# Loading the first C rows and the convolution weights in the previous image's tail, and moving the strided convolution and the gate products to other scan units

### What does this kernel compute?

```python
x, z = jnp.split(_conv1x1(input_f, in_w, in_b), 2, axis=1)   # 256 channels each, 32 x 32
f1 = _conv1x1(x, c1_w, c1_b)
f2 = _conv2s2(f1, c2_w, c2_b)      # strided convolution k = 0 of the kernel: 16 x 16
f3 = _conv2s2(f2, c3_w, c3_b)      # k = 1: 8 x 8
# scans of f1, f2, f3 in both directions, for each of 16 states n:
h = h * exp(delta * A) + delta * B[n] * x
y += C[n] * h                      # then + D * x, layer norm, sum of the levels
out = _conv1x1(y1 * jax.nn.silu(z), out_w, out_b)             # z is the gate
x = x + out
t = t + attention(ln(t)); t = t + ffn(ln(t))
```

### What was edited?

The first three C rows and C2 are loaded by the head, after its softplus and ahead of the output stores; C3 is loaded at the start of the image's own stage. The 32 convolution steps go from units 3 to 6 and 8 to 11 to units 0 to 2 and 5 to 6, the gate products from units 8 to 11, 20 to 23 and 29 to 34 to units 5 to 12 and 20 to 26, with their copies out of PSUM. The head's second step product goes to banks 0 and 1, and ScalarE's first steps come in unit 0. The output stores have a semaphore for each tile. The diff is cut; the declarations of semaphores, two waits on output tiles ahead of ScalarE's squares and GpSimd's first product, and unchanged lines are left out.

```diff
-CONV_AFTER = {_u: CONV_STEPS[4 * _u - 12:4 * _u - 8] for _u in range(3, 7)}
-CONV_AFTER |= {_u: CONV_STEPS[4 * _u - 16:4 * _u - 12] for _u in range(8, 12)}
-
-
-GATE_BANK = (2, 3, 2, 3)
-GATE_AFTER = ((8, 9, 10, 11), (20, 21, 22, 23), (29, 30, 31, 32), (31, 32, 33, 34))
-GATE_KEPT = (12, 24, 33, 35)
+CONV_AFTER = {0: CONV_STEPS[0:6], 1: CONV_STEPS[6:12], 2: CONV_STEPS[12:16], 5: CONV_STEPS[16:24], 6: CONV_STEPS[24:32]}
+
+
+GATE_BANK = (2, 3, 3, 2)
+GATE_AFTER = ((5, 6, 7, 8), (9, 10, 11, 12), (20, 21, 22, 23), (24, 25, 26, 26))
+GATE_KEPT = (9, 13, 24, 27)
...
-                pe.wait_ge(*s["step_act"](2))
-            mm = spread_dt(pe, 1, half, DT_BANK + j, 0, BANK, BANK * j)
+                pe.wait_ge(*s["rest_dve"](1))
+                pe.wait_ge(*s["xc_act"](1))
+            mm = spread_dt(pe, 1, half, (DT_BANK, 0)[half] + j, 0, BANK, BANK * j)
...
+        def first_loads(sp, s):
+
+            store_c(sp, s["xc_act"](1), s["c_out"], 0, 0, L1)
+            sp.wait_ge(*s["c_out"](16))
+            sp.wait_ge(*s["sp_dve"](5))
+            for j in range(3):
+                c_row(sp, j, s[f"c_in_{j}"])
+            sp.dma_start(C2, t["c2"]).then_inc(s["c2_in"].sem, 16)
...
-                        if j >= 3:
-                            sp.wait_ge(*weighed(LAST_UNIT[j - 3] + 1))
-                        row = j % N_STATE + N_STATE * (j // (2 * N_STATE)) if j < 4 * N_STATE else j - 2 * N_STATE
-                        sp.dma_start(CB[:, j % 3, :], t["c_rows"][L1 * row:L1 * row + L1].unsqueeze(0).broadcast_to((P, L1))).then_inc(c_in[j % 3].sem, 16)
-
-                    if r:
-                        sp.wait_ge(*head["sp_dve"].before())
-                    for j in range(N_LOADS):
+                        sp.wait_ge(*weighed(LAST_UNIT[j - 3] + 1))
+                        c_row(sp, j, c_in[j % 3])
+
+                    sp.dma_start(C3, t["c3"]).then_inc(c3_in.sem, 16)
+                    for j in range(3, N_LOADS):
                         load_c(j)
-                        if j == 2:
-                            sp.dma_start(C2, t["c2"]).then_inc(c23_in.sem, 16)
-                            sp.dma_start(C3, t["c3"]).then_inc(c23_in.sem, 16)
-                        elif j == N_STATE + 1:
+                        if j == N_STATE + 1:
...
-                    store_c(sp, head["xc_act"](1), head["c_out"], 0, 0, L1)
+                    first_loads(sp, head)
                     for ct, done in ((0, 1), (2, 2), (1, 3), (3, 4)):
                         sp.wait_ge(*fin_pool(done))
-                        sp.dma_start(t["y"][TURN * turn + r].rearrange("(j p two) l -> two j p l", p=P, two=2)[ct // 2, ct % 2], T[:, ct, :]).then_inc(stored.sem, 16)
-                    sp.wait_ge(*head["c_out"](16))
+                        sp.dma_start(t["y"][TURN * turn + r].rearrange("(j p two) l -> two j p l", p=P, two=2)[ct // 2, ct % 2], T[:, ct, :]).then_inc(stored[ct].sem, 16)
                     if r == TURN - 1:
-                        sp.wait_ge(*stored(16 * CT))
+                        for name in ("c_in_0", "c_in_1", "c_in_2", "c2_in"):
+                            sp.wait_ge(*head[name](16))
+                        for ct in range(CT):
+                            sp.wait_ge(*stored[ct](16))
...
-                                pe.wait_ge(*c23_in(32))
-                                pe.wait_ge(*step_act(2))
+                                if r:
+                                    pe.wait_ge(*head["c2_in"].before())
+                                    pe.wait_ge(*head["step_act"].before())
                             else:
+                                pe.wait_ge(*c3_in(16))
                                 pe.wait_ge(*conv_act(2))
...
-                                elif k == 0 and r:
-                                    pe.wait_ge(*head["rest_dve"].before())
-                                    pe.wait_ge(*head["xc_act"].before())
+                                elif k == 0:
+                                    pe.wait_ge(*step_act(2))
...
                             pe.wait_ge(*step_act(6))
-                            pe.wait_ge(*z_act(3))
                         elif m == 4:
                             pe.wait_ge(*step_act(14))
                         if m:
@@ -880,8 +891,6 @@
                         pe.wait_ge(*cen_sq(m + 1))
                         if m:
                             pe.wait_ge(*rstd_act(2 * m - 1))
-                        else:
-                            pe.wait_ge(*z_act(4))
...
-                                        pe.wait_ge(*(step_act((4, 6, 6)[n - 1]) if n else conv_act(2)))
+                                        pe.wait_ge(*(conv_act(2), conv_act(4), step_act(4), rest_dve(2))[n])
+                                        if n == 3:
+                                            pe.wait_ge(*dts_act(3))
                                     gate_conv(n, GATE_BANK[n], (ct,))
                         if u == 13:
                             pe.wait_ge(*conv_act(4))
-                            pe.wait_ge(*z_act(1))
+                            pe.wait_ge(*z_act(2))
...
-                            pe.wait_ge(*z_act(2))
+                            pe.wait_ge(*z_act(4))
...
-                            act.wait_ge(*stored.before())
+                            act.wait_ge(*stored[0].before())
                         if i == 3:
                             act.wait_ge(*scanned(STEP_AT[N_STATE]))
                         if i < 4:
-                            step(psum[:, BANK * DT_BANK:BANK * DT_BANK + L1], DELTA[i], 0, L1, *ITEMS[i][:2])
+                            bank = (None, 0, DT_BANK, DT_BANK)[i]
+                            step(psum[:, BANK * bank:BANK * bank + L1], DELTA[i], 0, L1, *ITEMS[i][:2])
...
-                        if u == 2:
+                        if u == 0:
                             steps(1)
+                        elif u == 2:
                             exponential(1)
                         elif u == 3:
                             quad(1, 0)
                         elif u == 5:
                             quad(1, 1)
-                        elif u == 7:
+                        elif u == 4:
                             keep_conv(0, 0)
                             keep_conv(0, 1)
-                            quad(1, 2)
-                        elif u == 12:
+                        elif u == 7:
                             keep_conv(1, 0)
                             keep_conv(1, 1)
+                            quad(1, 2)
...
-                        pool.wait_ge(*c_in[j % 3](16 * (j // 3) + 16))
+                        if j >= 3:
+                            pool.wait_ge(*c_in[j % 3](16 * (j // 3)))
+                        elif r:
+                            pool.wait_ge(*head[f"c_in_{j}"].before())
```

More of the change, by code:

```diff
@@ L100 @@
 HEAD_RAISES = {"conv_pe": 4, "conv_act": 4, "xp_pe": 2, "dts_act": 2, "hi_act": 1, "xc_act": 1, "low_act": 2, "rest_dve": 1, "low_done": 1,
-               "dt_pe": 2, "step_act": 2, "exp_act": 1, "quad_act": 3, "sp_dve": 5, "c_out": 16}
+               "dt_pe": 2, "step_act": 2, "exp_act": 1, "quad_act": 3, "sp_dve": 5, "c_out": 16,
+               "c2_in": 16, "c_in_0": 16, "c_in_1": 16, "c_in_2": 16}
 LEAD = 0.01414102567721349
@@ L342, in build @@
         x_in = signal("x_in", 32)
-        c23_in = signal("c23_in", 32)
+        c3_in = signal("c3_in", 16)
         proj_in = signal("proj_in", 16)
         w2_in = signal("w2_in", 16)
-        stored = signal("stored", 16 * CT)
+        stored = [signal(f"stored_{ct}", 16) for ct in range(CT)]
         gn_next = {name: signal(f"gn_{name}", n) for name, n in GN_RAISES.items()}
@@ L365, in build @@
         c_out = signal("c_out", 16 * 3)
-        c_in = [signal(f"c_in_{i}", 16 * len(range(i, N_LOADS, 3))) for i in range(3)]
+        c_in = [signal(f"c_in_{i}", 16 * len(range(i + 3, N_LOADS, 3))) for i in range(3)]
         b_rows = signal("b_rows", N_STEPS)
@@ L571, in vector_head @@
             nc.vector.tensor_tensor(SPL[64:96, spl], SPLR[64:96, cs], SPLT[64:96, cs], ALU.subtract).then_inc(s["low_done"].sem, 1)
+        def c_row(sp, j, done):
+            row = j % N_STATE + N_STATE * (j // (2 * N_STATE)) if j < 4 * N_STATE else j - 2 * N_STATE
+            sp.dma_start(CB[:, j % 3, :], t["c_rows"][L1 * row:L1 * row + L1].unsqueeze(0).broadcast_to((P, L1))).then_inc(done.sem, 16)
[6 more added lines that the diff above has]
+            sp.dma_start(C2, t["c2"]).then_inc(s["c2_in"].sem, 16)
         def store_c(sp, made, out, at, col, n):
@@ L634, in _ @@
                 sp.wait_ge(setup_pe, SETUP_PE + 1)
-                store_c(sp, first["xc_act"](1), first["c_out"], 0, 0, L1)
-                sp.wait_ge(*first["c_out"](16))
+                first_loads(sp, first)
+                for name in ("c_in_0", "c_in_1", "c_in_2", "c2_in"):
+                    sp.wait_ge(*first[name](16))
             @block.tensor
@@ L1233, in quad @@
```

(4 more changed lines are left out.)

### What does the profiler show before the change?

The page is one execution under the profiler, slowest core; times in us unless marked ns, Lnnn a source line. Parts: engine busy times, 40 slices in busy tenths (PEclk is TensorE's granted clock), DMA queues, the critical chain, the costliest instruction groups (busy, mean ns, idle before and its releaser), DMA issues. The chain is left out here.

```text
span 6071.3 us, 51854 instructions
## 1 busy us (share of the span) xinstructions
PE 5471.7 (90%) x17808; PEld 2532.4 (42%) x17808; DVE 4449.1 (73%) x5825; ACT 2546.8 (42%) x3390; POOL 3231.5 (53%) x1508
## 2 busy tenths in 40 slices
PE   7889998899988999889988899888998889988899
PEld 3343443434434444344433444334443344443444
DVE  4986669766697666967679675896758957599674
ACT  3633345333453334533345343553435524355243
POOL 2854448444583545835458253683527725378252
PEclk8999999999999999999999999999999999999999
DMA  4410024100341003400033000330004300043001
GB/s 164 143 63 1 19 107 143 49 1 28 108 145 35 0 28 119 142 28 1 28 126 138 26 1 28 139 133 18 1 29 153 128 7 1 36 159 115 7 1 42
DMA packets 101734, 400.57 MB, mean 66 GB/s; under 512 B 11480, under 2 KB 12528, under 8 KB 96896
## 3 DMA queue, kind: packets, MB, share of 16 engines
q1 hardware_dynamic: 101472, 397.26, 18.3%
HBM read 379.16 MB, written 18.06 MB: 65 GB/s over the span
## 5 line engine op out<-in xcount | busy, mean ns | idle before, releaser
L1834 POOL TENSOR_TENSOR arena<-arena 128x1024 f32<-128x1024 f32 x448 | 1079.4, 2409 | 1158.4 <-ACT arena L1439 1105.2
L1797 POOL TENSOR_TENSOR arena<-arena 128x1024 f32<-128x1024 f32 x512 | 1206.0, 2359 | 446.9 <-DVE arena L1504 218.7
L1504 DVE TENSOR_TENSOR_SCAN arena<-arena,ps 128x512 f32<-128x512 f32 x1024 | 1270.5, 1241 | 5.6 <-POOL arena L1797 3.3
L853 PE MATMUL ps<-arena,ident 128*128 128x512 f32 x2048 | 995.1, 605 | 33.3 <-POOL arena L1797 33.3
L1255 ACT ACTIVATE arena<-arena,vecs 128x1024 f32<-128x1024 f32 x512 | 586.5, 1147 | 738.8 <-DVE arena L1504 635.4
L1439 ACT ACTIVATE arena<-ps 128x1024 f32<-128x1024 f32 x512 | 519.7, 1025 | 666.5 <-PE ps L1036 648.6
L1663 DVE TENSOR_REDUCE maxima<-ps 128x1 f32<-128x1024 f32 x512 | 607.7, 1221 | 247.1 <-PE ps L1013 242.4
L1034 PE MATMUL ps<-qk_parts 128*128 128x512 f32 x2048 | 621.9, 426 | 24.9 <-DVE arena L1676 14.8
L827 PE MATMUL ps<-scans,sel 96*128 96x512 bf16 x1024 | 359.9, 394 | 294.7 <-DVE arena L1504 275.5
L1484 DVE TENSOR_TENSOR ps<-scans,ps 128x512 f32<-128x512 f32 x768 | 519.4, 677 | 71.1 <-PE ps L827 64.1
L853 PEld LDWEIGHTS ps<-arena,ident 128*128 128x128 f32 x2048 | 391.6, 194 | 360.6 <-issue 260.2
(11 more groups left out here) (183 smaller groups left out, 7750.2 us busy)
## 6 DMA issues: line engine op xcount, KB each, us to landing
arena<-c_rows SPq DMA_DIRECT2D x552, 512.0 KB, 3.6
arena<-in_x SPq DMA_DIRECT2D x34, 1024.0 KB, 7.9
arena<-in_fc SPq DMA_DIRECT2D x8, 2048.0 KB, 12.5
out<-arena SPq DMA_DIRECT2D x32, 512.0 KB, 2.7
arena<-in_proj SPq DMA_DIRECT2D x9, 1024.0 KB, 4.8
scans<-in_c SPq DMA_DIRECT2D x8, 1024.0 KB, 8.5
arena<-in_c SPq DMA_DIRECT2D x8, 1024.0 KB, 10.5
scans<-in_fc SPq DMA_DIRECT2D x1, 4096.0 KB, 18.3
```

The costliest lines, as they stand in the source:

```text
L853: mm = pe.matmul(out, ident[:], HC[u % 3][:, BANK * k:BANK * k + BANK], start=False, stop=n == N_STATE - 1)
L1504: ins = nc.vector.tensor_tensor_scan(h[:, cs][:, w], DECAY[u % 2][:, cs][:, w], ring(t)[:, w], start, ALU.mult, ALU.add)
L1797: ins = nc.gpsimd.tensor_tensor(HC[u % 3], H[:, u % 3, :], CB[:, j % 3, :], ALU.mult)
L1834: nc.gpsimd.tensor_tensor(sums, PR[:, 0, :] if kt == 1 else sums, PR[:, i % 4, :], ALU.add).then_inc(den_pool.sem, 1)
```

### How long did it take before?

| what | us |
|---|---|
| measured time, median of 3 (lowest, highest) | 6076.16 (6072.97, 6078.51) |
| the profiled execution's own time | 6077.53 |
| span of its trace | 6071.3 |
| TensorE matmul busy | 5471.7 (90%) |
| VectorE busy | 4449.1 (73%) |
| ScalarE busy | 2546.8 (42%) |
| GpSimd busy | 3231.5 (53%) |

### Faster or slower?

New time over old: 0.9953, so close to no change.

The kernel after takes 6046.36 us (median of 5 runs, 6041.48 to 6049.33) against 6076.16 us before (5 runs, 6071.37 to 6078.51): a ratio of 0.9953, 95% interval 0.9938 to 0.9967. The profiled execution took 6045.86 us; its span, from the core's first instruction to its last, is 6044.0 us, 27.3 us less than before. Part of the gain lies outside the span: in every run of the kernel after the time is 1.6 to 1.9 us longer than the span, in those of the kernel before 4.2 to 6.2 us (medians 1.8 and 5.2). No run shows what takes this time.

The account below looks back on a forecast made before the run. VectorE was taken to set the scan stage's pace, 3.48 us a unit. Net 4.2 + 1.6 - 1.0 - 1.5 + 0.5 = about 3.8 us an image, 27 us over seven, plus a little: 6046 us, 8 in 10 between 6028 and 6063.

Parts of the forecast that it names:

- the turn between the two loop passes: Where the first loop pass gives way to the second: a little more gain than the 27 us of seven images.
- The main cause: Image start: C rows issued after the output stores delay GpSimd 5.47 us, then TensorE; VectorE idles 0.60 and 3.64 us.
- How much of it comes back: Image start: early C rows return about 4.2 us an image; unit 2's sums and convolution add about 1 us wait.
- The clock: Units 0 to 2: convolution there may also keep TensorE's clock up, granted 0.83 in the following stretch; no time given.
- Convolution out of units 3 to 6: Units 3 to 6: moving convolution away saves VectorE 4 x 0.4 = 1.6 us an image.
- The dense units 5 and 6: Small steps plus gate pieces need about 4.7 us against 3.5, costing 1.5 us beyond what units 8 to 11 lose.
- The gates: Moved gates ending ahead of unit 27 give back a few tenths, entered as 0.5 us an image.
- the first image "gains nothing": Setup and first image: its loads now hold up the end of the setup, so gain is zero; seven images gain.
- 3.8 us an image: Net at each image's start: 4.2 + 1.6 - 1.0 - 1.5 + 0.5 us, 27 us over seven images.

### Why was the prediction right in its total, and which steps of it missed?

The forecast was 6046 us, between 6028 and 6063; 6046.36 us were measured. That the two agree within half a microsecond is luck. In the traces, the scan stages (first to last scan of an image) of images 2 to 8 gained 37.7 us, where 27 us were forecast, and about 3 us more at the turn between the two loop passes. The first image and the setup lost 7.0 us that the sum had at nothing, the time between the stages grew by 3.4 us, and about 3 us of the measured gain lie outside the core's span (time beyond the span: median 5.2 us before, 1.8 after).

- **The main cause, right.** The forecast said that the first C rows, issued only behind the output stores, held up GpSimd, then TensorE, then VectorE. With only those three loads put early, the kernel took 6050.97 us against 6073.42 us before in the same comparison. With the whole change made but the rows late again, it took 6079.8 us (ratio 1.0008, 0.9998 to 1.0017). The late C rows are the main cause: early, they bring 22.4 us by themselves, and nothing is won without them. The trace shows where they stood: they had been ready to load since 5303 us, but were issued at 5323.40 us, after the waits for the four output stores on the same queue. The Trainium skill, "DMA: Bandwidth & Descriptors" (Anatomy of one DMA — SWDGE (gpsimd) path), says that DMA engines don't wait on semaphores and that the wait is the issuing sequencer's. The trace agrees for SyncE's queue, on which these loads are.
- **How much of it comes back, nearly right.** Forecast: 4.2 us given back, about 1 us of new wait in unit 2, so 3.2. Measured: units 2 and 3 take 3.7 us less in the median of images 2 to 8 (0.69 and 2.96), and a wait of 0.69 us is left. TensorE did its queue in order, so whatever stood ahead of a B row delayed VectorE: with the C rows late and the rest of the change kept, eight convolution matmuls (1.91 us) ran ahead of the B rows while VectorE waited 5.24 us. The Trainium skill says that matmuls start and complete in program order ("PSUM — Partial Sum Buffer", Engine vs sequencer instructions); the trace agrees.
- **The clock was not the main cause.** The forecast thought that work in the idle units may also keep TensorE's clock up. It does: granted 1.00 instead of 0.50. But with the rows alone early, the clock stayed near half (0.52 over 9 us) and VectorE lost only 1.03 us there, against 0.60 + 3.64 us before, at half clock as well. With the rows late and the convolution early, the clock fell to 0.53 anyhow, behind 3.44 us in which TensorE stood idle. The clock has a share in the smaller part of the gain, which no run separates: the four pairs of the first sums took 5.34 us with the rows alone early and 3.43 us at full clock after. These 1.9 us are about what the eight convolution matmuls in unit 2 take (1.90 us).
- **Convolution out of units 3 to 6, right.** Forecast 1.6 us an image; four units lost 0.41 us each before, and none of it after.
- **The dense units 5 and 6, mis-sized.** Forecast: 1.5 us beyond what units 8 to 11 lost before. TensorE did need 4.80 us there against a unit's 3.48, as forecast (4.7). That is 1.32 us too much in each of the two, but B rows are made ahead of their use, and VectorE lost only 1.30 us for both, in unit 7. Another 0.37 us came back in unit 12, net 0.9 us.
- **The gates, mis-sized.** Forecast: 0.5 us back for the moved gates. Measured: 1.0 us, in units 35 to 37. But the dense units cost something only because of them: with the gates in their old units and everything else as after, the kernel took 6040.79 us, the stage was 0.3 us shorter still, and the 16 small matmuls in each of two units cost VectorE nothing. The gates' move contributes nothing to the gain.
- **The step that failed: the first image "gains nothing".** It loses about 7 us. The end of the setup now waits for the C rows and C2 to land, and the first scan starts at 107.01 us instead of 98.50. With the rows alone early it started at 104.17 us, so the rows make 5.7 of these 8.5 us and C2 the other 2.8. That image had no late rows to win back, so its scan stage got only 1.5 us shorter. With the setup's wait taken away, the first scan started at 98.09 us and GpSimd did not wait for its first row, but TensorE waited 5.31 us for C2 in unit 0, and 2.6 us were left up to the end of that stage. Before, C2 was issued at 97.95 us and not needed until 112.54 us. The cost of an earlier need was left out of the sum.
- **The step that offset it: 3.8 us an image.** The stages of images 2 to 8 are 37.7 us shorter together, 5.4 us each. The terms as measured give 3.7 + 1.6 - 0.9 + 1.0 = 5.4 us for the median image: the rows' term was 0.5 us too small, the dense units 0.6 us too dear, the gates 0.5 us too small. Images 3 and 7 gained more, 7.2 and 6.7 us, because they had worse stalls before. The turn between loop passes, forecast to bring a little more than the others, brought the least, 2.2 us: image 5 stood at 306.3 us before, near the first image. These outliers cancel; the last image, on which the forecast was sized, gained 5.3 us itself.
- **The time between the stages, 3.4 us more, not forecast and in part open.** Images 4 and 8, the last of a loop pass, take 1.3 us more each, which no run explains. Image 5 takes 4.0 us more and image 3 takes 3.4 us less. There a stretch near half clock lies in image 5 of the kernel after (granted 0.53 from 3454 to 3461 us) and in image 3 of the kernel before (0.53 from 1969 to 1976 us). Why it moved is open too.

### What carries over to other kernels?

A load that waits at the head of a stage is worth finding through the queue that issues it: ask not when its data are ready, but what stands ahead of it in that queue. Then follow one wait through the whole chain of in-order engines before pricing it, and look at each repetition, since here they gained from 2.2 to 7.2 us. Price the first repetition by itself: a prefetch that runs under the previous stage has nothing to run under there. When several moves come together, price each alone: here the early rows gave most, the early convolution gave the rest, and the moved gates gave nothing.

### What did the runs show of the hardware that was not expected?

With the rows late, filling TensorE with 24 matmuls just before its wait did not keep the clock up through it: granted 1.00 until 5332 us, then 0.90 and 0.53 in the next two stretches of 3 us, while and after it stood idle for 3.44 us. The diagonal products right after took 1.87 us for two instead of 1.02, much as the 1.91 us of the kernel before, where TensorE had been busy for only 3.53 us of the 8 ahead of that. So the early work bought nothing there, and its last part, eight matmuls ahead of the B rows, raised VectorE's wait from 3.64 us to 5.24.
